# A graph network layer on one core: unread products on TensorE between the loop's begin and the first chosen rows

## The edit

`stay_busy` is also called in steps 4, 5 and 6, with twelve products each, after `add_dst` and ahead of `turn_layer3`. The product that it makes is another in all its calls: the 128 x 128 identity by itself in f32 instead of 128 x 96 by 128 x 512 in bf16. The bank written is the same, number 0.

```diff
@@ stay_busy @@
                 for k in range(n):
-                    nc.tensor.matmul(ps[0:XP, 0, :], xb[:, 0, :], x_p[:, 0:512], start=True, stop=True)
+                    nc.tensor.matmul(ps[:, 0, 0:P], ident, ident, start=True, stop=True)
@@ step @@
-                stay_busy({S_N + 1: 3}.get(s, 0))
+                stay_busy({S_N + 1: 3}.get(s, 12 if AHEAD <= s < FIRST_SORTED else 0))
                 if 2 <= s <= S_N + 1:
                     turn_layer3(s - 2)
                 stay_busy({S_N: 4, S_N + 1: 2, S_N + 2: 8}.get(s, 0))
```

## The program it belongs to

```python
x_j, x_i = x[src], x[dst]
msg = concatenate([x_i, x_j - x_i], axis=-1)      # 64 wide
h = relu(msg @ W1 + b1)                           # 64
h = relu(h @ W2 + b2)                             # 128
h = relu(h @ W3 + b3)                             # 64
m = h @ W4 + b4                                   # 32
s = segment_sum(m, dst, 12500); cnt = segment_sum(ones, dst, 12500)
out = layernorm(x + s / maximum(cnt, 1)[:, None])
```

## Baseline

| | before |
|---|---|
| time, median of 3 runs | 2450.17 us (2447.28 to 2451.92) |
| profiled execution, its own time | 2439.55 us |
| its span | 2437.8 us |
| mean granted TensorE clock | 0.817 |
| TensorE busy (PE) | 1762.9 us (72%) |
| VectorE busy | 999.0 us (41%) |
| GpSimd busy | 1064.6 us (44%) |
| granted clock and busy TensorE, 180 to 240 us | 0.56, 16.34 of 60 us |
| the same, 240 to 260 us | 0.83, 15.39 of 20 us |
| DMA share, 240 to 260 us | 0.99 |

### One profiled run, no edit

How to read it: one execution, slowest core, us unless ns; L and a number is a source line. 1 busy time by engine, 2 the same in 40 slices (tenths; PEclk the granted TensorE clock), 3 DMA queues, 4 the chain that set the end, 5 groups by cost and what they waited for, 6 DMA issues and landing times.

```text
span 2437.8 us, 41203 instructions
## 1 busy us (share of the span) xinstructions
PE 1762.9 (72%) x14067; PEld 1156.6 (47%) x14067; DVE 999.0 (41%) x3158; ACT 626.6 (26%) x953; POOL 1064.6 (44%) x1101
## 2 busy tenths in 40 slices
PE   3243877777877877777777777777777787777797
PEld 2111554554554554555454455455444455545564
DVE  3673434333433343434333434334343334343356
ACT  2252222222222222222222222222222222222234
POOL 5276444434445344444534434534444534444311
PEclk9975878877788787887888888888788878788798
DMA  5353543444444444344434444444444434434431
GB/s 128 101 116 95 179 140 110 134 141 130 114 142 117 120 142 132 113 138 139 126 114 130 117 139 139 126 114 143 134 117 130 127 114 142 137 113 134 139 115 51
DMA packets 197032, 306.57 MB, mean 126 GB/s; under 512 B 84518, under 2 KB 90009, under 8 KB 196256
## 3 DMA queue, kind: packets, MB, share of 16 engines
q1 hardware_dynamic: 161485, 267.17, 35.2%
q0 software_dynamic: 34656, 34.90, 7.6%
q10 hardware_dynamic: 682, 1.85, 0.3%
HBM read 289.68 MB, written 13.92 MB: 125 GB/s over the span
## 4 chain that ended last, share of the span: by engine, by line
PE 50%; another core or an unknown queue 19%; issue 17%; DVE 7%; ACT 3%; DVEq 1%; DMA 1%; SPq 1%; POOL 0%; ACTq 0%; POOLq 0%
PE ps L957 24%; PE ps L989 7%; PE ps L981 6%; PE ps L997 3%; PE ps L1009 3%; PE ps L1012 2%; PE ps L901 2%; PE ps L971 2%; PE ps L919 2%; DVE region L1400 1%; ACT work L716 1%; DVEq L1413 1%; DVE region L1367 1%; ACT work L724 1%
## 5 line engine op out<-in xcount | busy, mean ns | idle before, releaser
L585 POOL DMA_INDIRECT xj<-z_rows,src_t x1043 | 1013.0, 971 | 1246.9 <-PE ps L919 795.1
L957 PE MATMUL ps<-region,x_p 128*96 128x127 bf16 (+54 forms) x6780 | 603.3, 254 | 253.4 <-issue 239.9
L957 PEld LDWEIGHTS ps<-region,x_p 128*96 128x96 bf16 x6780 | 542.2, 157 | 372.1 <-issue 361.2
L1367 DVE TENSOR_SCALAR region<-region,cst 128x1629 bf16<-128x1629 int16 x480 | 284.9, 647 | 340.0 <-PE ps L957 267.6
L989 PE MATMUL ps<-work,w3s 128*64 128x512 f32 x784 | 315.4, 751 | 20.0 <-ACT work L724 19.2
L724 ACT ACTIVATE work<-ps,b2s 128x512 f32<-128x512 f32 x392 | 260.8, 686 | 260.4 <-remote 213.5
L997 PE MATMUL ps<-cst,work 128*128 128x128 f32 x784 | 145.6, 315 | 220.6 <-ACT work L731 198.9
L1382 DVE COPY work<-ps 128x512 f32<-128x512 f32 x194 | 133.2, 687 | 415.8 <-PE ps L997 208.2
L731 ACT ACTIVATE work<-ps,b3s 128x512 f32<-128x512 f32 x196 | 134.7, 687 | 606.9 <-remote 488.3
L981 PE MATMUL ps<-work,w2s 64*128 64x512 f32 x784 | 248.6, 714 | 7.6 <-ACT work L716 7.6
L716 ACT ACTIVATE work<-ps,b1s 128x512 f32<-128x512 f32 x196 | 134.6, 687 | 392.0 <-PE ps L901 360.2
(11 more groups left out here) (156 smaller groups left out, 943.2 us busy)
## 6 DMA issues: line engine op xcount, KB each, us to landing
dstb<-dst_rows SPq DMA_DIRECT2D x196, 252.0 KB
region<-src_rows SPq DMA_DIRECT2D x120, 391.2 KB
region<-src_rows SPq DMA_DIRECT2D x60, 407.2 KB
region<-src_rows SPq DMA_DIRECT2D x60, 403.2 KB
region<-src_rows SPq DMA_DIRECT2D x60, 376.2 KB
region<-src_rows SPq DMA_DIRECT2D x60, 375.8 KB
region<-src_rows SPq DMA_DIRECT2D x60, 374.0 KB
region<-src_rows SPq DMA_DIRECT2D x60, 366.2 KB
```

What stands on the lines that cost most here:

```text
L585: pool.indirect_dma_start(out=xj[:, u, j % UT, j // UT, 0:w], out_offset=None, in_=rows, in_offset=bass.IndirectOffsetOnAxis(ap=cols[:, j: ...
L957: chosen = nc.tensor.matmul(ps[0:XP, XBANK[h], lo - h * UE:hi - h * UE], xb[:, a, :], hot[:, q % QN, at + lo:at + hi], start=not begun[h], ...
L1367: nc.vector.tensor_scalar(hot[:, q % QN, 0:CW[c]], spread[:, q % QE, 0:CW[c]], cst[:, C_PID:C_PID + 1], None, ALU.is_equal).then_inc(s_hot, 1)
```

## Timing with the edit

New time over old: 1.0033, so close to no change.

| | before | after |
|---|---|---|
| median of 42 runs | 2447.11 us | 2456.25 us |
| lowest and highest | 2439.18 to 2465.41 us | 2445.89 to 2465.3 us |
| profiled execution, its own time (span) | 2439.55 us (2437.8) | 2450.19 us (2448.4) |
| mean granted clock | 0.817 | 0.820 |

The ratio of the times, after to before, is 1.0033 (95% interval 1.0022 to 1.0043): the kernel became slower by 8.1 us (5.4 to 10.5), the ratio less one times 2447.11 us. Single runs of one kernel scatter by more than that, so one trace beside another shows where work stands, and less surely what it costs.

A forecast was written before the change was run, and what follows sets the result against it. TensorE, the largest part of the chain, was taken to bound steps 5 and 6: step 4 0, step 5 +2.5, step 6 +3.1, less 2 us absorbed in step 7, given as +3.5 us: 2453.7 us, range 2445 to 2463.

The forecast's parts named there:

- A product is two records and costs some 0.26 us at the higher level, 0.44 at the lower: Steps 4 to 6: a record adds 0.13 us at the higher clock, 0.22 at the lower; twelve products cost 3.1 or 5.3.
- Step 4's twelve fit into its waits and cost nothing: Step 4: TensorE's waits for a relu (3.54 us) and VectorE's pick (5.62 us) hold the twelve products; 0 us.
- Step 5: +5 us of products, 2.5 us back by the clock: Step 5: products add about 5 us, an earlier clock rise shortens the rest by perhaps 2.5 us; +2.5 us.
- Step 6: +3.1 us: Step 6, where TensorE works nearly without a pause: twelve products lie on the path at the higher-level price; +3.1 us.
- 2 us are absorbed in step 7's slow start: Step 7: TensorE arrives about 5.6 us later; waits without a shown cause there absorb 2 us of it.
- The strongest way to the other side: Steps 5 to 7: higher clock throughout, slow issue absorbed, some 6 us earlier, 2444 us; faster by over 0.2% given 0.14.
- The older products cost the same in the new form: The 24 older products: two records of 0.13 us each against one of 0.25 us, so about the same cost.

## Looking back

### Why the prediction was right in the time and too small in the difference

The main cause of the outcome: the unread products lengthened TensorE's path by about the time that each takes on the engine, and over the whole kernel nothing gave it back. With 36 of them the kernel became slower by 8.1 us (5.4 to 10.5), 0.22 us each; with 36 instead of twelve in each step it lost 25.7 us (18.9 to 32.8), 0.24 us for each of the 108. A product takes 0.23 us on the engine at the higher clock level (twelve in 2.78 us in the trace after). That the loss goes with the number of products is shown; that it is the engine's own time and nothing else is not, since stops for instructions and gains behind them enter it with both signs. Nor is it shown step by step: step 4's twelve alone cost 6.1 us (2.0 to 10.3), step 6's alone 3.2 (-0.7 to 6.9), and step 5's were not tried alone; what is left for them by subtraction, -1.2 us, is known to some 6 us.

The predicted time, 2453.7 us, lay 2.6 us under the measured 2456.25, and a slowdown was named. That closeness is partly luck: the forecast was built on the median of three runs before, 2450.17 us, and 42 runs gave 2447.11. The predicted difference was 3.5 us, less than half of the 8.1 measured. And the outcome called likeliest (0.48) was a change within 0.2%; the measured +0.33% (0.22 to 0.43) fell to "slower by over 0.2%", given 0.38.

- *A product is two records and costs some 0.26 us at the higher level, 0.44 at the lower.* Right at the higher level: 24 records for twelve, 0.23 us each. In step 4, where the clock rose midway (granted 0.71 from 221.58 to 225.43 us), each took 0.32; the price at the lower level alone no trace of the changed kernel shows.
- *Step 4's twelve fit into its waits and cost nothing.* This is the step that failed: the waits were taken as free room. With the products in step 4 alone the kernel was slower by 6.1 us (2.0 to 10.3). The waits of 3.5 and 5.6 us in the trace before didn't take them up. In the loop's first 40 us the engines get their instructions slowly, one in 1.4 to 3.5 us, while GpSimd's gathers run, and TensorE seems to live on a stock; so, at least, the stops read, for which the profile names no cause. With twelve products, 24 records, in step 4 alone it stopped at the 55th record after the loop's begin, inside step 4, until 4.2 us after the gathers had paused, and only then did the rest of step 4. Before, it had done all of step 4 and the first turns of step 5, 48 records, by then. Added instructions so move the stop to an earlier place in the program. The likely cost of that, as this trace shows it: step 5's turn came late, the gathers that wait for it stood still for 9.1 us instead of 4.9 to 6.2, and the slow stretch that goes with them ended later, in step 7's chosen rows.
- *Step 5: +5 us of products, 2.5 us back by the clock.* The trace of after had more back: from step 5's `add_dst` to the next turn 6.64 us with products against 7.95 without, as the step ran at the higher level (granted clock 1.00), where it had been at the lower (0.53). The Trainium skill, "TensorE: Matmul & The Clock Gate", section "What's actually happening", says that "the default state is throttled, and activity releases the throttle"; the trace agrees, but the activity was hardly that of the products. The clock that had risen during step 4's twelve was lost again behind the stops (0.50 from 231.46 to 233.47 us) and rose as the rest of step 4, which came late, ran without a pause into step 5. With products in step 4 alone, step 5 ran at 1.00 as well (239.00 to 242.92 us). So the gain stood behind work that had come late, and the times show no net gain from it.
- *Step 6: +3.1 us.* The products were 2.8 us, but the step got longer by 5.7 us (5.25 to 10.98), with stops for instructions among the products. With the twelve in step 6 alone the kernel lost 3.2 us (-0.7 to +6.9).
- *2 us are absorbed in step 7's slow start.* Not seen at this size: the stretch of chosen rows took 15.4 us (251.95 to 267.32) where it took 13.7, and 16.9 in another trace without products. Its slow part doesn't need full DMA engines; it goes with the gathers, and ends 1.4 to 6 us after them. A delay that is long enough does miss it: with 36 products a step the rows took 6.7 us.
- *The strongest way to the other side: the higher clock through steps 5 to 7 and a slow start wholly absorbed, 6 us faster.* The clock did stay at the higher level from step 5 to the first chosen rows (1.00 from 234.33 to 251.95 us), but then fell (0.65 to 260.74), and the slow start wasn't missed.
- *The older products cost the same in the new form.* Right: with that part of the change alone the time was +0.7 us (-2.9 to +4.4).

That the slow supply goes with the gathers was shown by holding them back at the loop's begin: VectorE's 59 window copies, more than half of which had come singly and 1.4 us apart, ran in 9.75 us, and the stops moved to where the gathers then ran, to TensorE's chosen rows at one in 2.8 us; the kernel lost 26.0 us (18.3 to 33.8) by it. What stays open: how the 8.1 us divide between the steps, as the single parts are known only to about 4 us; by what path the stop in step 4 costs time, which is clear in two traces but hardly in that of the changed kernel; and whether the products would cost less without the slow supply at the loop's begin, since with the gathers held in both kernels they cost 5.5 us by the ratios and 8.1 by the medians, within the scatter of six runs each.

### What to carry to other kernels

A wait at the begin of a long unrolled stretch isn't surely free room for extra instructions (twelve products put ahead of 9 us of waits cost 6.1 us): count the engine's records up to the first "issue" waits, and see which other engine's bursts these waits go with. Products that nobody reads can pay only if the higher clock gives back more in what follows than they take on the engine; that case no run here shows: one step ran at the higher clock, and the 36 products were paid all the same. Where one trace shows less than the runs scatter by, multiply the suspected cost and read the slope; then look in that trace for what else has moved, as here 7 us of a slow stretch that was missed.

### What the hardware showed that was not expected

- While GpSimd issues indirect gathers, one in 1.25 us, TensorE and VectorE get through one in 1.4 to 3.5 us once a first run of instructions is used up, at a DMA share as low as 0.13 (28 GB/s). After the long run of gathers the engines ran freely 4 to 6 us behind its end: 4.2 us with the products in step 4 alone, 5.5 us for VectorE in the kernel before (222.82 to 228.27 us), 6.0 us with the gathers held (267.70 to 273.68 us). Behind the shorter bursts at step 7 it was about 1.4 to 2.5 us (251.68 to 253.11 in the kernel before). Why gathers do this isn't shown. The Trainium skill, "Runtime: NRT & Kernel Launch", section "Instruction fetch mechanics", says that a sequencer fetches its instructions itself, in blocks of 16 KiB, and that the cost is "mostly hidden". The size agrees with the profile before (115 packets and 1.88 MB on the first instruction queue, 16.3 KB each). If the stops are missing instructions, as they are read here, the cost isn't hidden in this stretch; no trace shows the fetches themselves beside the stops.
- TensorE's stock behind the loop's begin lasted for 55 matmul records, with 55 and 56 weight loads, in two traces that stopped with different instructions, and for 58 in the trace after, where the gathers had paused in between.
- The same kernel, the one before, took 2450.19 us on one chip and 2411.79 us on another.
